# Root products inside the message stages, every second message tile as two halves, written-out table gathers, a later list

### What does this kernel compute?

```python
def _rgcn_conv(x, src, dst, etype, W, root, b):
    x_src = x[src]
    seg = dst * num_rel + etype
    sums = jax.ops.segment_sum(x_src, seg, num_segments=num_nodes * num_rel)
    cnt = jax.ops.segment_sum(jnp.ones((src.shape[0],), dtype=x.dtype), seg, num_segments=num_nodes * num_rel)
    mean = sums / jnp.maximum(cnt, 1.0)[:, None]
    mean = mean.reshape(num_nodes, num_rel, -1)
    out = jnp.einsum('nri,rio->no', mean, W)
    return out + x @ root + b
...
h = _rgcn_conv(x, src, dst, edge_type, W1, root1, b1)
h = jax.nn.relu(h)
out = _rgcn_conv(h, src, dst, edge_type, W2, root2, b2)
```

### What was edited?

The ten root steps (five row groups, two halves of the columns) of the first two convolutions move out of the phase of products into the message stage: two stand ahead of its tiles, and one stands behind every eighth tile. They add straight into the PSUM banks of the messages, so that the second half of the columns is cut at column 512. R is no longer written there, and the biases are added elsewhere. In all three message stages every second tile is made as two float32r halves: ScalarE writes the weighted high part, VectorE the low part, and TensorE takes each with an unweighted float32r one-hot. VectorE's loop over message tiles is written out, and so are GpSimd's two loops of table gathers, which now read their indices where they are and make no copy. The list of further edges is made in the third convolution, and the second message stage waits for the node lists instead.

```diff
@@ -38,6 +38,8 @@
 NV = -(-(E // 171) // NVB) * NVB
 GB = 6
 RB = 8
+TW = 2
+NW = NT // TW
 MB = 4
 GU = 2 * GB
 CW = NP // 2
...
@@ -56,11 +58,13 @@
 
 
         x = sb("x", [P, NG, D])
-        h = sb("h", [P, NG, D])
         hT_hi = sb("hT_hi", [P, KT, NP], F32R)
         hT_lo = sb("hT_lo", [P, KT, NP], F32R)
         w_hi = sb("w_hi", [P, 2, KT, HALF], F32R)
         w_lo = sb("w_lo", [P, 2, KT, HALF], F32R)
+        with nc.sbuf_tensor("msg", [P, 2, MB, D], F32R) as msg:
+            pass
+        h = sb("h", [P, NG, D])
         R = sb("R", [P, NG, 780])
         arena = sb("arena", [P, 6528 + GB * D])
         raw = arena[:, 0:4608].rearrange("p (b k n) -> p b k n", b=2, k=KT)
@@ -76,7 +80,14 @@
         mx_scr = [arena[:, o:o + NP] for o in (7040, 9600, 10240)]
         hrow = arena[0:2 * NG, 10880:10880 + 2 * P].rearrange("p (b n) -> p b n", b=2)
 
+        with nc.sbuf_tensor("onehot_r", [P, MB, P], F32R) as onehot_r:
+            pass
         onehot = sb("onehot", [P, MB, P])
+        late_hi, late_lo = (t[:].rearrange("p k n -> p (k n)")[:, 0:MB * D].rearrange("p (b n) -> p b n", b=MB)
+                            for t in (hT_hi, hT_lo))
+
+        def parts_of(ph):
+            return (late_hi, late_lo) if ph == 2 else (msg[:, 0], msg[:, 1])
         counts = sb("counts", [P, 2, NG, NP])
         C = counts[:, 0]
         CT = counts[:, 1]
...
@@ -239,6 +249,8 @@
 
 
         LEAD = 2
+        ROOT_T = 48
+        NG_GAP = 8
 
         def sides_at(stride, i, n=10):
             return list(range(stride * i // n, stride * (i + 1) // n))
@@ -461,12 +473,6 @@
             pool.iota(iota16[:], [[1, NP + 1]], base=0, channel_multiplier=0, allow_small_or_imprecise_dtypes=True).then_inc(S["consts"], 1)
             pool.iota(iota128[:], [[P, EC]], base=0, channel_multiplier=0, allow_small_or_imprecise_dtypes=True).then_inc(S["consts"], 1)
 
-            def indices(table, it, j, k):
-
-                pool.tensor_copy(ixb[:, j:j + GB], ix[:, table, ds(GU * it + j, GB)]).then_inc(S["pool_idx"], 1)
-                pool.wait_ge(S["pool_idx"], NT // GB * k + 2 * it + j // GB + 1)
-                pool.sem_inc(S["pool_nop"], 1)
-
             def gathers(phase):
 
                 table = (0, 0, 3)[phase]
@@ -478,44 +484,33 @@
 
             pool.wait_ge(S["srt_tab"], 1)
             pool.wait_ge(S["kinv_st"], 16)
-            with pool.Fori(0, NT // GU) as it:
-                for j in range(GU):
-                    if j % GB == 0:
-                        pool.wait_ge(S["w_done"], 2 * it + j // GB + 1)
-                        indices(2, it, j, 0)
-                    pool.indirect_dma_start(out=kgat[:, j, :], out_offset=None, in_=kinv_d,
-                                            in_offset=bass.IndirectOffsetOnAxis(ap=ixb[:, j:j + 1], axis=0)).then_inc(k_in[j // GB], 16)
+            for t in range(NT):
+                if t % GB == 0:
+                    pool.wait_ge(S["w_done"], t // GB + 1)
+                pool.indirect_dma_start(out=kgat[:, t % GU, :], out_offset=None, in_=kinv_d,
+                                        in_offset=bass.IndirectOffsetOnAxis(ap=ix[:, 2, t:t + 1], axis=0)).then_inc(k_in[t // GB % 2], 16)
             pool.wait_ge(S["w_done"], NT // GB + 2)
             for g in range(NG):
                 pool.wait_ge(u_st[g], 16 * (ST_C1 + 2 * R0))
             gathers(0)
 
             pool.wait_ge(S["urow_st"], 16)
-            def urow_out(it, j):
-
-                pool.wait_ge(k_in[j], 16 * GB * it + 16 * GB * (NT // GU + 1))
-                pool.tensor_copy(ix[:, 3, ds(GU * it + GB * j, GB)], urow_g[:, GB * j:GB * (j + 1)]).then_inc(S["urow_ok"], 1)
-
-            def lookup(it, first):
-                for j in range(2):
-                    indices(1, it, GB * j, 1)
-                    if not (first and j == 0):
-                        pool.wait_ge(S["urow_ok"], 2 * it + j - 1 + 1)
-                        pool.sem_inc(S["pool_nop"], 1)
-                    for k in range(GB * j, GB * (j + 1)):
-                        pool.indirect_dma_start(out=urow_g[:, k:k + 1], out_offset=None, in_=urow_d,
-                                                in_offset=bass.IndirectOffsetOnAxis(ap=ixb[:, k:k + 1], axis=0)).then_inc(k_in[j], 16)
-                    if j == 1:
-                        urow_out(it, 0)
-                    elif not first:
-                        urow_out(it - 1, 1)
-            pool.sem_inc(S["urow_ok"], 1)
-            lookup(0, True)
-            with pool.Fori(1, NT // GU) as it:
-                lookup(it, False)
-            urow_out(NT // GU - 1, 1)
-            pool.wait_ge(S["urow_ok"], NT // GB + 1)
-            pool.wait_ge(S["ov_ok"], 1)
+            def urow_out(b):
+
+                pool.wait_ge(k_in[b % 2], 16 * GB * (NT // GU + b // 2 + 1))
+                pool.tensor_copy(ix[:, 3, GB * b:GB * (b + 1)], urow_g[:, GB * (b % 2):GB * (b % 2 + 1)]).then_inc(S["urow_ok"], 1)
+
+            for b in range(NT // GB):
+                if b >= 2:
+                    pool.wait_ge(S["urow_ok"], b - 1)
+                for k in range(GB):
+                    pool.indirect_dma_start(out=urow_g[:, GB * (b % 2) + k:GB * (b % 2) + k + 1], out_offset=None, in_=urow_d,
+                                            in_offset=bass.IndirectOffsetOnAxis(ap=ix[:, 1, GB * b + k:GB * b + k + 1], axis=0)).then_inc(k_in[b % 2], 16)
+                if b:
+                    urow_out(b - 1)
+            urow_out(NT // GB - 1)
+            pool.wait_ge(S["urow_ok"], NT // GB)
+            pool.wait_ge(S["l_ix"], 1)
             for g in range(NG):
                 pool.wait_ge(u_st[g], 16 * (ST_C2 + 2 * R0))
             gathers(1)
@@ -589,10 +584,7 @@
                     lo = 1
                 with act.Fori(lo, nr) as it:
                     pair(it)
-                for j in range(2):
-                    split(0, o + 2 * nr + j + 1)
-                    for g in range(NG):
-                        evac(0, o + 2 * nr + j, g, R[:, g, j * HALF:(j + 1) * HALF], None)
+                split(0, o + 2 * nr + 1)
 
             def hc_part(it, j, i):
 
@@ -662,6 +654,23 @@
                 each_further(act, n_ov, tile)
                 split(0, Q_GCN)
 
+            def messages(ph, t0=0, t1=NT):
+
+                for t in range(t0, t1):
+                    if t % TW == TW - 1:
+                        n = NT * ph + t
+                        act.wait_ge(g_in[n % RB], 16 * (n // RB + 1))
+                        act.wait_ge(S["agg_pe"], n + 1 + RB - TW * MB)
+                        act.activation(parts_of(ph)[0][:, t // TW % MB, :], ring[:, n % RB, :], cp,
+                                       scale=wgt[:, ph // 2, t:t + 1]).then_inc(S["msg_hi"], 1)
+
+            def messages_root(ph, q):
+                messages(ph, 0, ROOT_T)
+                split(0, q)
+                messages(ph, ROOT_T)
+                act.wait_ge(S["evac"], 5 * (q - 2) + 2)
+                act.sem_inc(S["evac"], 2 * NG)
+
             act.wait_ge(S["consts"], 14)
             act.sem_inc(S["evac"], 2)
             for j in range(2):
@@ -670,12 +679,16 @@
             split(0, 0)
             transpose(0, rl)
             phase(Q_C1, R0, ST_C1)
+            act.wait_ge(S["w_done"], NT // GB + 2)
+            messages_root(0, Q_C2)
             transpose(1, rl)
             phase(Q_C2, R0, ST_C2)
+            messages_root(1, Q_L1)
             ln(1)
             transpose(2, rl)
             relations(Q_L1, ST_L1)
             further()
+            messages(2)
 
             for s in range(NG):
                 act.wait_ge(S["ct_tp"], s + 1)
@@ -937,15 +950,36 @@
                                       None, ALU.is_equal).then_inc(S["c_oh"], 1)
                 return side
 
-            def messages(ph):
-
-                with dve.Fori(0, NT // GU) as it:
-                    for o in range(GU):
-                        t = o + GU * it
-                        b = o % MB
-                        dve.wait_ge(S["agg_pe"], NT * ph + t + 1 + RB - MB)
-                        dve.tensor_scalar(onehot[:, b, :], iota[:, 1:P + 1], tab[:, 1, ds(t, 1)], wgt[:, ph // 2, ds(t, 1)],
+            def messages(ph, t0=0, t1=NT):
+
+                hi, lo = parts_of(ph)
+
+                def low(t):
+
+                    k = NW * ph + t // TW
+                    b = t // TW % MB
+                    dve.wait_ge(S["msg_hi"], k + 1)
+                    dve.scalar_tensor_tensor(lo[:, b, :], ring[:, (NT * ph + t) % RB, :], wgt[:, ph // 2, t:t + 1],
+                                             hi[:, b, :].bitcast(F32), ALU.mult, ALU.subtract).then_inc(S["msg_lo"], 1)
+
+                for t in range(t0, t1):
+                    b = t % MB
+                    dve.wait_ge(S["agg_pe"], NT * ph + t + 1 + RB - MB)
+                    if t % TW == TW - 1:
+                        dve.tensor_scalar(onehot_r[:, b, :], iota[:, 1:P + 1], tab[:, 1, t:t + 1], None,
```

(92 more changed lines are left out.)

### What did one profiled run look like?

One profiled execution on the slowest core, in us unless ns is written; L12 is line 12 of the kernel. 1 busy time (PEld: TensorE's weight loads), 2 busy tenths in 40 slices (PEclk: granted clock), 3 DMA queues, 4 the chain that ended last, 5 costly groups with the idle time before them and its releaser, 6 DMA issues.

```text
span 2484.6 us, 34116 instructions
## 1 busy us (share of the span) xinstructions
PE 2063.8 (83%) x10546; PEld 1771.6 (71%) x10547; DVE 1185.7 (48%) x2113; ACT 697.2 (28%) x899; POOL 563.0 (23%) x586
## 2 busy tenths in 40 slices
PE   3999889989997599869999999977989656667885
PEld 3999876568787495469999999964566655637775
DVE  5841222244342262245555555442233689546995
ACT  1222220012221020024555444431010256113553
POOL 0001765600007716502222222104620000000000
PEclk9999899999999699989999999988999867775555
DMA  3456547834444238737788777757840022001211
GB/s 108 151 179 179 153 118 261 271 100 146 142 151 130 68 116 266 245 114 232 254 257 255 256 256 246 253 196 237 272 132 7 18 80 88 13 24 43 64 64 52
DMA packets 206670, 385.13 MB, mean 155 GB/s; under 512 B 19347, under 2 KB 174373, under 8 KB 206590
## 3 DMA queue, kind: packets, MB, share of 16 engines
q1 hardware_dynamic: 173934, 253.16, 31.5%
q0 software_dynamic: 31216, 128.89, 17.0%
q10 hardware_dynamic: 1440, 1.97, 0.2%
HBM read 295.56 MB, written 88.39 MB: 155 GB/s over the span
## 4 chain that ended last, share of the span: by engine, by line
PE 60%; DVE 16%; issue 10%; DMA 6%; POOL 4%; ACT 2%; another core or an unknown queue 1%; DVEq 1%; SPq 0%; ACTq 0%; POOLq 0%
PE ps L1557 35%; PE ps L1465 13%; POOL counts L486 3%; DVE arena L1247 2%; DMA arena<-in_L_gnn_W_rel 2%; DVE arena L1270 2%; DVE arena L1278 2%; PE ps L1570 1%; PE ps L1757 1%; PE ps L1683 1%; PE ps L1724 1%; PE ps L1450 1%; PE ps L1448 1%; PE ps L1772 1%
## 5 line engine op out<-in xcount | busy, mean ns | idle before, releaser
L1557 PE MATMUL ps<-w_hi,hT_hi 128*128 128x384 f32 x2172 | 770.2, 355 | 70.0 <-DVE hT_lo L994 25.6
L1557 PE MATMUL ps<-w_lo,hT_hi 128*128 128x384 f32 x2172 | 744.2, 343 | 3.7 <-issue 3.6
L1557 PE MATMUL ps<-w_hi,hT_lo 128*128 128x384 f32 x2172 | 743.7, 342 | 3.7 <-issue 3.7
L1557 PEld LDWEIGHTS ps<-w_hi,hT_hi 128*128 128x128 f32 x2172 | 422.1, 194 | 83.1 <-issue 53.0
L1557 PEld LDWEIGHTS ps<-w_lo,hT_hi 128*128 128x128 f32 x2172 | 421.8, 194 | 6.6 <-issue 6.5
L1557 PEld LDWEIGHTS ps<-w_hi,hT_lo 128*128 128x128 f32 x2172 | 420.8, 194 | 4.9 <-issue 4.9
L1465 PE MATMUL ps<-arena,onehot 128*128 128x512 f32 x1008 | 335.9, 492 | 29.8 <-issue 19.3
L1465 PEld LDWEIGHTS ps<-arena,onehot 128*128 128x128 f32 x1008 | 189.9, 191 | 176.5 <-issue 164.6
L476 POOL DMA_INDIRECT arena<-U,ix x252 | 251.2, 997 | 209.2 <-PE ps L1465 90.4
L1724 PE MATMUL ps<-R,arena 128*128 (+2 forms) x1000 | 206.8, 388 | 67.2 <-ACT arena L735 67.2
L1724 PEld LDWEIGHTS ps<-R,arena 128*128 128x128 f32 x1000 | 198.2, 300 | 82.7 <-issue 79.4
(11 more groups left out here) (226 smaller groups left out, 2103.6 us busy)
## 6 DMA issues: line engine op xcount, KB each, us to landing
arena<-in_L_gnn_W_rel SPq DMA_DIRECT2D x74, 1152.0 KB, 5.7
U<-arena SPq DMA_DIRECT2D x292, 192.0 KB
arena<-in_L_gnn_W SPq DMA_DIRECT2D x36, 1152.0 KB
U<-z SPq DMA_DIRECT2D x28, 864.0 KB
arena<-terms_d SPq DMA_DIRECT2D x42, 320.0 KB, 3.9
arena<-rows_d SPq DMA_DIRECT2D x21, 320.0 KB, 3.7
arena<-in_L_gnn_root SPq DMA_DIRECT2D x4, 1152.0 KB
arena<-U,ix POOLq DMA_INDIRECT x252
```

The costliest lines, as they stand in the source:

```text
L1557: ins = pe.matmul(acc, l, r[:, j, kt, :], start=(n == 0), stop=(n == 3 * KT - 1))
```

### What were the times without the change?

| what | value |
|---|---|
| time, median of 3 runs | 2469.65 us (2461.72 to 2480.0) |
| time of the profiled execution, its span | 2486.36 us, 2484.6 us |
| TensorE matmul busy | 2063.8 us (83%) |
| VectorE, ScalarE, GpSimd busy | 1185.7, 697.2, 563.0 us |
| mean granted clock of TensorE | 0.881 of full speed |
| message stages, by the trace | 392.3 to 511.3, 935.5 to 1054.0, 1711 to 1832 us |
| in these stages, DMA share and rate | 0.78 to 0.80, 252 to 264 GB/s |

### What was expected?

The prediction took TensorE and GpSimd's gathers to set the end in turn. Gains of 11 and 4 us (second convolution), 16 (first) and 9 (third) sum to 40, less 6 for instruction waits: 2436 us, range 2405 to 2472.

### What happened to the run time?

Run time went up by 2.0%.

| | before | after |
|---|---|---|
| time, median of 10 runs each | 2479.64 us | 2524.62 us |
| ratio of after to before | | 1.0203 (95% interval 1.017 to 1.0235) |
| span of the profiled execution | 2484.6 us | 2522.9 us |
| TensorE matmul busy | 2063.8 us | 2026.0 us |
| first gather of message stage 1, 2, 3 | 368.9, 921.6, 1700.3 us | 393.2, 958.1, 1735.4 us |

The account below looks back on a forecast made before the run.

Parts of the forecast that it names:

- The step that failed: First convolution's table loop: 0.7 us lost per six gathers (1.93 us between starts across a copy, 1.24 without), 10 us in all.
- The way to the other side: Message stages: instruction fetches of written-out code stall tiles by 10 to 20 us a stage, ending near 2490 us; slower 0.11.
- TensorE's single terms: Message stages: a tile as halves about 0.70 us against 1.30; ten root steps, columns cut, some 35 us.
- the saving of 25 us in each of three stages: Message stages: 42 tiles made as halves save 25 us of TensorE in each of three.
- The second message stage: Second convolution: stage ends near 1042 us, a gain of 11 us, and 4 more as one addition leaves the end.
- The third stage: Third message stage, bound by GpSimd's gathers: 119 us becomes 105 and a last landing, a gain of 9 us.
- The first stage: First convolution: root half of some 17 us goes inside, stage grows 11 us; with the table loop's 10 us, gain 16 us.
- the 24 us that were left after the loop's 10: Whole kernel: forecast gain without the table loop's 10 us, from a sum of 40 us less 6 for instruction waits.

### Why was the prediction wrong?

**Main cause.** The change took out 28 copies on GpSimd, one ahead of every six table gathers, and with them a pause of about 0.7 us each. While the gathers run closer, the other engines stand still for longer, and the two stages with table gathers grew by 24.3 and 30.7 us. With the copies put back, and all else as changed, the kernel took 2470.6 us instead of 2524.6; with the loops without copies as the only change it took 1.030 of the time before. In the lookups of the second convolution TensorE did 36 matmuls in 68 us instead of 217, at a DMA share of 0.03. Over all 84 lookups TensorE stood still for 71 us, against 41 before: 45.7 us ahead of matmuls that wait for nothing in the program (18.6 us before), and 24.5 us in two waits for VectorE. In the weights' gathers of the first convolution it waited for ScalarE instead, 32.9 us against 5.7, while ScalarE stood up to 21.3 us and no engine was seen to end its wait. What in the chip holds the other engines up is open, and a pause without the copy was not tried. It is not that stores had no room: the one store issued in those 68 us moved within 1.6 us.

**The step that failed** was "the table loop loses about 0.7 us per six gathers, 10 us in all". It counted the copy as a pause of GpSimd alone and gave the pause back as time. Each gather did come 1.25 us after the other, as forecast, and the loop still ended 23 us later: in four waits, 42.2 us, GpSimd stood for VectorE, which stood behind ScalarE, whose four waits there ended 2.3 to 3.8 us after GpSimd had paused. And the second loop, the lookups of the second convolution, which lost its copies too, has no term in the prediction: it cost 30.7 us. The trace of the kernel before does not show what a copy was for: the ends of ScalarE's 15 waits there that no engine ended (those over 1.5 us) lie anywhere from 1.3 to 8.8 us behind the last copy, at copies 8 to 10 us apart. It does show that the lookups were a slow stage already, with 37.2 us of TensorE's work in 68 us at a granted clock of 0.70.

**The way to the other side**, written-out code whose instruction fetches stall the tiles, was named by what happens and not by where. The prediction looked for stalled instructions in the message stages, where the gathers fill the DMA engines. The message stages did not lose: -1.1 us, -10.2 us and +1.3 us. The stall came in the stage that moves next to nothing, 3 GB/s. Nor was the written-out code its cause: with the copies back the code is as long, and the loss is gone.

**TensorE's single terms were right, their sum was not.** A message tile as two float32r halves was put at 0.70 us and took 0.71 where TensorE ran through; a root step (one row group of one half of the columns) with its columns cut, at about 4 us, took 4.17. But in the second message stage the 42 tiles as halves kept TensorE busy for 43.5 us, 1.04 each, and the saving of 25 us in each of three stages did not come: making all tiles in f32 again, with the copies in place, lengthened the first two stages by 10.9 and 12.0 us and shortened the third by 3.7.

**The second message stage** was to gain 11 us and the addition behind it 4; they gained 10.2 and 4.2. The first of these is in part luck: counted from the last relation product, the first message product came after 12.1 us instead of some 17, and the rest of the stage took 131.1 us instead of 124.

**The third stage** was to gain 9 us because GpSimd would need 0.94 + 0.30 us a gather. The low parts that VectorE now makes lengthen a gather: 1077 ns with halves, 964 without. The 84 gathers alone then need 84 x 1.38 = 116 us, and the stage took 131.2 us against 129.9. With all tiles in f32 and the copies kept it took 127.2 us, against 130.9 with halves.

**The first stage** was to gain 6 us besides the loop, and gained 1.1: a root half of 17 us off the path against tiles and root steps that take 11 us more. From the first gather to the first message product passed 24.0 us before and 8.8 after, 15 us less; from there to the sums 118.5 us before and 132.5 after, 14 us more.

**What the rest of the change is worth.** With the copies kept, root products between the tiles, halves and the later list came to 0.9979 of the time before (0.9956 to 1.0003): about nothing, and not the 24 us that were left after the loop's 10. Of the halves' gain and loss the run with all tiles in f32 shows 18 us; which part ate the rest was not separated.

### What carries over to other kernels?

A short pause in a row of small gathers can be worth more than it costs: here 0.7 us ahead of every six was worth 54 us. So a loop on one engine is not priced by that engine alone; before a pause is taken out, look at what the other engines do while the loop runs. And when a stall has to be placed, a low DMA share is no sign that the other engines run; whether an engine stood at a transfer is read from the packets of that transfer and from the program's waits, not from the label of the wait alone.

### What was not expected of the hardware?

- Lookups of table rows of 4 bytes, 128 to a gather and a gather every 1.25 us, kept the DMA share at 0.03 with 3 GB/s moved, and in that time instructions reached TensorE 2 to 3 us apart and ScalarE stood 53.4 us. Longer breaks, by one and by two copies ahead of every six gathers, cut the longest wait to 15.3 and 8.3 us. The page "DMA: Bandwidth & Descriptors" of the Trainium skill, section "Queues, rings and completion order", says that each DMA engine goes round the queues that have work, a packet at a time; by that rule a store has its turn within a burst, and this trace agrees: the one store issued among the lookups, at 834.6 us, had moved its 192 KB by 836.1 us. What holds the other engines up instead was not tried.
- GpSimd's gather took 1077 to 1094 ns while VectorE made low parts from two operands in SBUF, and 964 ns without them. The page "SBUF — State Buffer" of the Trainium skill, section "SBUF: two separate sides", says that a VectorE operation with two SBUF inputs and a GpSimd operation that reads SBUF exclude each other on a shared port; the two runs agree with it in direction.
